# A decoder layer on eight cores: ScalarE writes each attention exponential in two types, and the low halves of expert weights move to VectorE

**Trace summary.** One profiled execution on the slowest core, in us unless ns is written; L12 is line 12 of the kernel. 1 busy time (PEld: TensorE's weight loads), 2 busy tenths in 40 slices (PEclk: granted clock), 3 DMA queues, 4 the chain that ended last, 5 costly groups with the idle time before them and its releaser, 6 DMA issues.

```text
span 265.8 us, 6481 instructions; the slowest of 8 cores (260.2 to 265.8 us)
## 1 busy us (share of the span) xinstructions
PE 228.9 (86%) x2567; PEld 174.1 (65%) x2567; DVE 193.9 (73%) x349; ACT 140.6 (53%) x334; POOL 160.5 (60%) x146
## 2 busy tenths in 40 slices
PE   7497899999997998979797958898586798999994
PEld 3385347555684666655464636787576798999894
DVE  2748599493533586898989997899923895899843
ACT  2667898975731277575673846357403660465000
POOL 5099724604090068979898899557879604607593
PEclk9889799999999999999999996589999999999999
DMA  5999762305969970069409960000259046971001
GB/s 152 281 277 342 272 203 97 111 2 86 155 263 136 127 300 1 2 96 188 202 2 128 273 242 2 1 2 4 33 143 391 38 44 178 376 256 70 2 0 63
DMA packets 11753, 36.84 MB, mean 139 GB/s; under 512 B 5506, under 2 KB 6274, under 8 KB 8778
## 3 DMA queue, kind: packets, MB, share of 16 engines
q1 hardware_dynamic: 11724, 36.44, 51.3%
HBM read 30.96 MB, written 0.42 MB: 118 GB/s over the span
## 4 chain that ended last, share of the span: by engine, by line
PE 32%; DVE 25%; DMA 16%; issue 9%; ACT 7%; POOL 6%; SPq 3%; POOLq 1%; DVEq 0%; ACTq 0%
PE psum L1224 20%; DVE ew_lo L862 7%; DMA raw<-ctx 7%; POOL acc L612 5%; DMA raw<-expert_w 5%; DVE negm L1078 5%; PE psum L1423 3%; DVE P_hi L1153 3%; PE psum L1430 2%; DMA QS<-qx_hi 2%; PE psum L1270 2%; DMA gateB<-gate_scratch 2%; ACT P L829 2%; ACT ew_hi L645 1%; ACT probs L725 1%
## 5 line engine op out<-in xcount | busy, mean ns | idle before, releaser
L598 POOL TENSOR_TENSOR P_lo<-P,P_hi 128x400 f16<-128x400 f32 (+1 forms) x48 | 62.2, 1303 | 32.7 <-DVE P_hi L1153 32.7
L1224 PE MATMUL psum<-nT_hi,ew_hi 128*128 128x100 f16 (+1 forms) x368 | 68.0, 227 | 3.0 <-DVE tmp L975 1.7
L1224 PE MATMUL psum<-nT_lo,ew_hi 128*128 128x100 f16 (+1 forms) x368 | 68.1, 227 | 0.0
L1224 PE MATMUL psum<-nT_hi,ew_lo 128*128 128x100 f16 (+1 forms) x368 | 68.1, 227 | 0.0
L645 ACT ACTIVATE ew_hi<-raw 128x512 f16<-128x512 f32 x64 | 37.1, 621 | 17.6 <-DMA raw<-expert_w 13.7
L829 ACT ACTIVATE P<-psum 128x400 f32<-128x400 f32 (+1 forms) x48 | 24.1, 502 | 33.3 <-PE psum L1473 33.1
L612 POOL TENSOR_TENSOR acc<-acc,tmp 128x800 f32<-128x800 f32 (+1 forms) x15 | 25.0, 1664 | 26.5 <-DVE tmp L975 24.6
L862 DVE SCALAR_TENSOR_TENSOR ew_lo<-raw,ew_hi 128x512 f16<-128x512 f32 x53 | 39.6, 795 | 0.0
L1224 PEld LDWEIGHTS psum<-nT_hi,ew_hi 128*128 128x128 f16 x368 | 36.6, 99 | 3.6 <-DVE tmp L975 2.1
L1153 DVE CAST P_hi<-P 128x400 f16<-128x400 f32 (+1 forms) x48 | 32.8, 684 | 6.7 <-ACT P L829 6.7
L1224 PEld LDWEIGHTS psum<-nT_lo,ew_hi 128*128 128x128 f16 x368 | 36.6, 99 | 0.1
(11 more groups left out here) (160 smaller groups left out, 542.7 us busy)
## 6 DMA issues: line engine op xcount, KB each, us to landing
raw<-expert_w SPq DMA_DIRECT2D x16, 1024.0 KB, 13.4
raw<-xqkv_w SPq DMA_DIRECT2D x3, 1024.0 KB, 10.0
raw<-ctx SPq DMA_DIRECT2D x4, 722.0 KB, 8.8
KS<-k_hi SPq DMA_DIRECT2D x8, 361.0 KB, 6.9
raw<-qkv_w SPq DMA_DIRECT2D x2, 1024.0 KB, 12.7
KS<-k_lo SPq DMA_DIRECT2D x4, 361.0 KB, 9.9
raw<-qkv_w SPq DMA_DIRECT2D x2, 512.0 KB, 7.5
raw<-out_w SPq DMA_DIRECT2D x1, 1024.0 KB, 7.0
```

The lines of the kernel that those rows point to most:

```text
L598: pool.tensor_tensor(P_lo[r][0:m, 0:HB * T], P32[r][0:m, :], P_hi[r][0:m, 0:HB * T], ALU.subtract).then_inc(p_los, 1)
L1224: mm = pe.matmul(dst, a, b, start=(n == 0), stop=(n == 3 * KD - 1), skip_group_check=parts > 1)
```

**Starting point.**

- median of the runs: 267.38 us (267.25 to 270.99)
- profiled execution, its time: 267.62 us
- its span, slowest core (4): 265.8 us
- spans of the eight cores: 260.2 to 265.8 us
- busy, share of the span: TensorE 86%, VectorE 73%, GpSimd 60%, ScalarE 53%
- mean granted TensorE clock, core 4: 0.961

**Reference program.**

```python
x = x + self_attention(layernorm(x))              # 16 heads of 32, distance decay
q = layernorm(x) @ Wq;  k, v = ctx @ Wk, ctx @ Wv  # x: (16,100,512), ctx: (16,722,512)
attn = softmax(einsum('bhqd,bhkd->bhqk', q, k) * 32 ** -0.5)
x = x + einsum('bhqk,bhkd->bhqd', attn, v) @ W_proj + b_proj
t = layernorm(x)
gate = top6(softmax(t @ router_w.T + router_b)), made to sum to 1, 0 for other experts
x = x + sum over the 16 experts of (t @ expert_w[e]) * gate[e]
```

**Patch.** ScalarE reads the scores twice from PSUM: one exponential to `P_hi` (f16), one to `P32` (f32). VectorE's cast is gone, and with it its semaphore; GpSimd waits on the exponentials instead. ScalarE waits for the products that read the old `P_hi`, where it waited for GpSimd's old `P_lo`. No chunk of expert weights (nor of the projection `wp`) is in `ON_POOL` any more: 13 chunks' low halves go from GpSimd to VectorE, and ScalarE's scaling in place of these chunks goes away. The context chunks stay on GpSimd.

```diff
@@ -132,9 +132,6 @@
     for _c, _chunk in zip((2, 3, 4, 5) if _unit == KD else (1, 3, 4, 5), chunks_of(_piece)):
         SPLIT_AT.setdefault((_unit, _c), []).append(_chunk)
-
-        if _c in (1, 3) and _unit < NU - 1:
-            ON_POOL.add(_chunk)
@@ -594,7 +591,7 @@  (GpSimd)
                 r, m = n % PR, CS[c]
-                pool.wait_ge(p_his, n + 1)
+                pool.wait_ge(p_exp, n + 1)
                 pool.tensor_tensor(P_lo[r][0:m, 0:HB * T], P32[r][0:m, :], P_hi[r][0:m, 0:HB * T],
                                    ALU.subtract).then_inc(p_los, 1)
@@ -644,10 +641,6 @@  (ScalarE)
                 last = act.activation(split_of(piece)[0][:, kd, :], raw_of(piece)[:, kd, :], ACT.Copy,
                                       scale=weight_scale(piece))
-                if chunk in ON_POOL and weight_scale(piece) != 1.0:
-
-                    last = act.activation(raw_of(piece)[:, kd, :], raw_of(piece)[:, kd, :], ACT.Copy,
-                                          scale=weight_scale(piece))
                 last.then_inc(split_hi, 1)
@@ -825,7 +818,8 @@  (ScalarE)
                 act.wait_ge(st_mm, n + 1)
-                need(act, p_los, n - PR + 1)
+                need(act, pv_mm, n - PR + 1)
+                act.activation(P_hi[r][0:m, 0:HB * T], bank(4 + n % 2, m, HB * T), ACT.Exp, scale=SCALE)
                 act.activation(P32[r][0:m, :], bank(4 + n % 2, m, HB * T), ACT.Exp, scale=SCALE).then_inc(p_exp, 1)
                 evacuate((u, c))
@@ -1148,9 +1142,6 @@  (VectorE)
                 if c < HB and u + 1 < NU:
                     maximum((u + 1) * HB + c)
-                dve.wait_ge(p_exp, n + 1)
-                need(dve, pv_mm, n - PR + 1)
-                dve.tensor_copy(P_hi[r][0:m, 0:HB * T], P32[r][0:m, :]).then_inc(p_his, 1)
                 if c == PV_LAG and u > 0:
                     normalise(u - 1)
```

More of the change, by code:

```diff
@@ L301, in decoder_layer @@
         max_mm, max_rd, max_tr, max_ev = sem("max_mm"), sem("max_rd"), sem("max_tr"), sem("max_ev")
-        st_mm, p_exp, p_his, p_los, pv_mm = sem("st_mm"), sem("p_exp"), sem("p_his"), sem("p_los"), sem("pv_mm")
+        st_mm, p_exp, p_los, pv_mm = sem("st_mm"), sem("p_exp"), sem("p_los"), sem("pv_mm")
         nrm, att_rd, at_tr, at_hi, at_lo = sem("nrm"), sem("att_rd"), sem("at_tr"), sem("at_hi"), sem("at_lo")
```

**Forecast.** VectorE's queue was taken to bound the second attention, with TensorE's own work next; about half of TensorE's 17 us idle comes back, so 267.4 - 9 = 258.4 us, range 251 to 266.5.

**Effect.** The kernel now needs 3.3% less time.

The changed kernel takes 259.45 us in the median, against 268.48 us for the kernel before in the same comparison: a ratio of 0.967 (95% interval 0.963 to 0.971). The profiled execution took 258.97 us; its slowest core spans 257.2 us, where it was 265.8.

What follows compares the result with a forecast made beforehand.

Steps and rivals of the forecast that it cites:

- such load makes TensorE wait for the row maxima: Second attention, 93 to 195 us: both queues run in order, so TensorE sits 9.3 us until VectorE's row maximum is read.
- VectorE's queue, not ScalarE's, sets the pace: Second attention's 48 steps: VectorE, busy 60.6 of 68 us in the long stretch, was said to set the pace.
- VectorE loses 32 us of casts and gains 10.6 us of low halves, net 22: Second attention: 48 casts leave VectorE, 13 low halves at 813 ns come from GpSimd; net 22 us less in 102.
- GpSimd loses 16 us: Second attention: GpSimd gives up 13 low halves at 1,268 ns each, 16 us.
- ScalarE gains 16 us net, to near 76: Second attention: 13 scalings go (8 us), 48 exponentials come (24 us); this fits into ScalarE's 33 us of waiting.
- TensorE's own work, 84 us, is the next bound, and some 9 of its 17 us idle come back: Second attention: TensorE's work, about 84 us in 102, bounds next; about half of its 17 us idle returns, some 9 us.
- New waits through ScalarE: Steps with an evacuation, a high half and two exponentials come near two microseconds on ScalarE, as long as a step.
- What follows moves earlier as a whole: Everything after 195 us is untouched by the change and moves earlier as a whole.
- The way to the other side: Scores' bank held for two exponentials, TensorE waits 0.3 us more in most steps, clock drops: about 274 us; slower 0.07.

**Why the prediction came near, and which of its steps failed.**

The forecast was 258.4 us, 9 us less than before; measured were 259.45 us, 9.0 us less than the 268.48 us of the same comparison, a ratio of 0.967. The direction and the main place of the gain were right. That the number came so near is in part luck: one term of the sum was mis-sized and one left out.

**The main cause.** The gain comes from VectorE's casts of the exponentials leaving its queue. With the double exponential alone (the low halves left on GpSimd) the ratio is 0.960 (0.953 to 0.966), all of the whole change's gain. With the cast put back on VectorE into a tile that nothing reads, in the changed kernel, the ratio to before is 0.995 and the stretch of the 48 steps is 101.9 us again, where it was 100.7 us before and 91.0 us after. The cast costs in two ways, and the prediction saw one:

- *Its work and its wait in VectorE's queue.* In the changed kernel a maximum over the exponentials in the cast's place, into columns that nothing reads, 0.56 us each, which leaves GpSimd's instructions nearly alone, costs 4.9 us of the stretch (95.9 against 91.0 us). The prediction argued that such load makes TensorE wait for the row maxima. It did not: that wait is 5.6 us with the unused maximum and 5.4 us in the kernel after, though VectorE is busy 88 us of the stretch in the one and 69 us in the other. About 4 of the 4.9 us are busy time of TensorE (83.8 against 79.9 us, medians of the eight cores, for the same products) at a granted clock of 0.93 in place of 0.96, and about 1 us is idle time.
- *The exclusion of GpSimd.* The cast and GpSimd's instructions hold each other up. An undisturbed cast takes 0.36 us and an undisturbed `P_lo` (GpSimd's rest of the exponentials) 0.94 us; in the kernel before the means were 0.68 and 1.30 us, and one cast took 1.73 us, until GpSimd's instruction beside it had ended. Going from the unused maximum to the unused cast costs 6.0 us more (101.9 against 95.9 us), though an undisturbed cast is the shorter instruction of the two. All of it is idle time of TensorE (19.1 against 12.6 us), and its wait for the row maxima is 9.4 us again, as it was before (9.3 us). And the kernel before, with nothing changed but its cast written as a maximum over an axis of length one, is faster: ratio 0.989 (0.981 to 0.996).

The Trainium skill, SBUF — State Buffer, section "SBUF: two separate sides", states this as a rule: VectorE and GpSimd share one pair of SBUF ports, held by one instruction for its whole length while the other blocks, where VectorE's instruction uses both of its ports or has two SBUF inputs while GpSimd's reads SBUF. The trace agrees for the cast, by the 1.73 us above. For the low halves, which have two SBUF inputs, it agrees on VectorE's side: 674 ns at the shortest and 840 ns in the mean in the steps of the kernel after, while `P_lo` beside them never took more than 1,022 ns. On GpSimd's side it shows behind the steps, in the experts: a 128x800 sum that starts at 230.56 us, 0.15 us behind the first of four low halves of VectorE, takes 4.08 us, and another at 250.62 us, with no low half beside it, 1.88 us. The Trainium skill, VectorE: DVE Perf Modes, section "The perf-mode tier table", has `tensor_reduce` at one rate only; here it took 0.56 us for 400 columns where the cast took 0.36 us.

**Step by step.**

- *VectorE's queue, not ScalarE's, sets the pace.* Right in that the gain lies in VectorE's casts, wrong in the reason. Loading that queue again with the unused maxima left TensorE's wait for the row maxima at 5.6 us, and putting 13 low halves into it, in the kernel before, made the kernel faster. By these runs what delays the maxima is the hold-up of the cast beside GpSimd, not the sum of VectorE's work.
- *VectorE loses 32 us of casts and gains 10.6 us of low halves, net 22.* Half failed. (The rows have 32.8 us of casts, which gives the 22; 32 less 10.6 would be 21.4.) The 32 us that the casts were busy were in good part waiting for GpSimd: 48 undisturbed casts at 0.36 us are 17.3 us. And the 13 low halves priced as 10.6 us lost did not cost that: alone, on the kernel before, they made it faster (ratio 0.987, 0.982 to 0.992). GpSimd then had 13 instructions fewer to meet the casts, whose mean fell from 657 to 505 ns, and ScalarE 13 scalings fewer; how much each of these gave is not shown. On top of the double exponential they gave nothing that can be measured: 0.960 without them, 0.967 with them, and the intervals overlap; the stretches are 90.8 and 91.0 us.
- *GpSimd loses 16 us.* Its busy time fell by 31 us, from 82 to 51: besides the 13 chunks, the 48 `P_lo` took 45.7 us in place of 62.3. This shortening the prediction left out.
- *ScalarE gains 16 us net, to near 76.* It came to 70.1 us. Two exponentials in a row overlap: over the 48 pairs of the kernel after the second starts 0.40 us behind the first in the median, although one takes about 0.50 us, which is 0.10 us a pair, 5 us in all. The rows show a pair that overlaps by more, 0.14 us.

```profile
127.81 0.53 ACT L822 ACTIVATE P_hi<-psum 128x400 f16<-128x400 f32 x1
128.20 0.53 ACT L823 ACTIVATE P<-psum 128x400 f32<-128x400 f32 x1
128.59 0.66 ACT L642 ACTIVATE ew_hi<-raw 128x512 f16<-128x512 f32 x1
```

  The Trainium skill, ScalarE: Activation LUTs, section "What ACT_TABLE_LOAD costs", puts the overlap of ACTIVATEs in a row at about 93 ns; the trace agrees, with 90 to 160 ns and 100 ns in the median. That ScalarE had room for its work held: it still waits 15.6 us for scores, after 33.1 us.
- *TensorE's own work, 84 us, is the next bound, and some 9 of its 17 us idle come back.* (The two windows add up to 85.1 us.) The direction held, the split did not. On the slowest cores idle time fell by 5.4 us (16.9 to 11.5), and TensorE's busy time, which the prediction held fixed, by 3.6 us (84.1 to 80.5), at a granted clock of 0.96 in the stretch in place of 0.93. By the medians of the eight cores it is 6.7 us of idle time and 2.6 us of busy time. In the second part, 161 to 195 us before and 157 to 185 us after, the clock was 0.80 and then 0.88, a mean of spells at 2.4 and at 1.2 GHz (before, from 165 to 175 us, it was 0.50 throughout, the lower level). So 9 us was about the right sum of a term mis-sized, the idle time, and a term left out, the busy time.
- *New waits through ScalarE.* They are there. The chain of waits of the kernel after, at the start of one unit (start us, us, what), runs through two pairs of exponentials and what ScalarE does behind them, then through VectorE's low half, which waits for ScalarE's high half, and a row maximum, before TensorE goes on at 117.74 us:

```profile
111.41 0.78 PE psum L1421 x8
112.19 0.28 PE psum L1464 x4
...
112.75 0.51 ACT P_hi L822
113.25 0.39 ACT P L823
113.65 0.37 ACT k_hi L749
...
114.40 0.50 ACT P_hi L822
114.91 0.38 ACT P L823
115.31 0.66 ACT ew_hi L642
115.99 0.04 DVE ew_lo L856
...
116.79 0.91 DVE negm L1072
...
117.74 0.51 PE psum L1414 x2
```

- *What follows moves earlier as a whole.* It did: 71.9 us lay behind the stretch on the slowest core before (193.9 to 265.8 us), 72.8 us after (184.4 to 257.2 us).
- *The way to the other side*, ScalarE as the pace at some 274 us, did not come about: in the whole stretch the transposed score products wait 0.2 us for an exponential, and ScalarE is busy 70 of 92 us.

Not settled: how the 4.9 us of VectorE's own load divide between the wait and the work, since no run had the one without the other, and what made TensorE's clock lower under that load. On cores of equal granted clock the 4.9 us are less: with the unused maximum a core at 0.98 took 94.3 us for the stretch, in the kernel after a core at 0.98 took 90.7 us, 3.6 us apart.

**What to carry to other kernels.**

When an instruction's mean is well above its own shortest time, its busy time holds waits: look at minimum, median and maximum of the same instruction on VectorE and on GpSimd before pricing work moved between them, and price a move by the undisturbed time plus the collisions that it takes away or makes. The busy share of an engine does not tell which of its neighbours it delays: here VectorE was as busy with the unused maxima as with the casts, and TensorE's wait for the row maxima was there with the casts only. Taking one short, frequent VectorE copy out of the way of GpSimd can be worth more than its own time, and a slower form that leaves GpSimd alone can be the faster one. A sum by durations can come out right with two of its terms wrong, so a forecast that hit still wants each half of the change run by itself.

**What was not expected of the hardware.**

- A VectorE cast from f32 to f16 in SBUF (128x400) took 0.36 us alone and up to 1.73 us beside GpSimd; a maximum over an axis of length one, with the same values as its result, took 0.56 us and never more than 0.57 us. With it, or with a maximum into four columns, in the cast's place GpSimd's `P_lo` (128 rows) took 975 and 966 ns in the mean, where it took 1,190 and 1,299 ns beside the cast.
- VectorE's two-input low half (128x512) stretched beside GpSimd from 0.68 us up to 2.36 us, by the spread in the kernel after. The longest, at 235.11 us, stands behind the 48 steps, beside a 128x800 sum of GpSimd; within the steps none took over 1.13 us.

```profile
L856 DVE SCALAR_TENSOR_TENSOR ew_lo<-raw,ew_hi x64: 674/684/2359, 107.9 to 238.0; 128x512 f16<-128x512 f32 x64
```
